# First-layer quads turned on TensorE at the start, the first layer in two PSUM banks, side products of 272 columns, and new steps for the quads

### What is the reference?

```python
# layer 0: per sample, W and b chosen by a session id
h   = gelu(einsum('bct,bch->bht', x * channel_mask, W_sess[ids]) + b_sess[ids])   # 128 -> 256
x1  = x + (einsum('bht,hs->bst', h, W2) + b2) * time_mask                         # 256 -> 128
# layer 1: a dense 2048 x 2048 product and a gated low-rank one
base   = einsum('btd,od->bto', x1, W)
logits = einsum('btd,ed->bte', x1, Wr) + 5.0 * one_hot(ids)                       # 8 experts
gates  = softmax over the two largest logits, 0 elsewhere
lora   = einsum('bter,bte,eor->bto', einsum('btd,erd->bter', x1, A), gates, B)    # rank 16 each
out = x1 + base + 2.0 * lora
```

### Which lines change?

- From group 2 on, the head and the rest of a side weight lie side by side, and one matmul of 272 columns replaces two of 136; sample 0 sums in `side_ps`, sample 1 in a bank of its own, `spare_ps`, and VectorE adds the two halves (`keep_side`, on ScalarE before). In groups 0 and 1 sample 0 does this and sample 1 keeps its three matmuls.
- `hidden_ps` (two banks) and `delta_ps` become two banks, `layer0_ps`, used in turn; the two halves of `hidden` stand two tiles apart.
- Quads 8 to 45 (group 0's second half, group 1, 14 of group 2) are turned by four TensorE transposes into `spare_ps` and copied by ScalarE, where VectorE's block transposes turned them; later quads stay on VectorE, at other steps.
- The quads' steps are listed: from group 2 on `layer0_out` and the first half of `hidden` fall on the tiles that end a sum (15, 31, 47, 63, 81, 99, 117). GpSimd's sums for the later groups are spread over four steps.

```diff
-def quad_step(q):
-    return int(4 + 5.4 * (q - FIRST_QUADS)) if q < 27 else 111 + 5 * (q - 27)
-def next_quad_step(q):
-    return int(6 + 7.2 * q)
+FIRST_QUAD_STEPS = [4, 10, 15, 20, 25, 31, 37, 42, 48, 53, 59, 65, 71, 76, 82, 87, 93, 99, 107, 112, 117, 122, 127, 133]
+QUAD_STEPS = [9, 15, 25, 31, 41, 47, 57, 63, 69, 75, 81, 87, 93, 99, 111, 117]
+LAST_TURNED = 2 * QUADS + 14
+READING = {30, 31, 32, 33, 83, 84, 85, 98, 99, 100, 101, 117, 118, 119, 0, 1}
+def turning_steps(q):
+    free = [n for n in range(QUAD_STEPS[q] + 11, 2 * N) if n % N not in READING]
+    return free[0:8:2]
...
-        hidden_ps = [ctx.enter_context(nc.psum_tensor(f"hidden_ps{h}", [P, CHUNK], F32)) for h in range(HALVES)]
-        delta_ps = ctx.enter_context(nc.psum_tensor("delta_ps", [P, CHUNK], F32))
+        layer0_ps = [ctx.enter_context(nc.psum_tensor(f"layer0_ps{h}", [P, CHUNK], F32)) for h in range(HALVES)]
+        spare_ps = ctx.enter_context(nc.psum_tensor("spare_ps", [P, CHUNK], F32))
...
+        def layer0_bank(q, use):
+            return layer0_ps[(q + use) % 2]
+        def side_place(g, t):
+            if known(g, 0) or known(g, 1):
+                return side_ps[:, 2 * t * SIDE:(2 * t + 2 - t) * SIDE], t == 0
+            return (side_ps if t == 0 else spare_ps)[:, 0:2 * SIDE], True
...
# ScalarE
+            def copy_turned(g, q):
+                number, c, t = quad_no(g, q), q // CHUNKS, q % CHUNKS
+                sc.wait_ge(quad_turned, number - FIRST_QUADS + 1)
+                wait_overwritten(sc, g, c, t // 2)
+                nc.scalar.copy(x1t[:, c, t * CHUNK:(t + 1) * CHUNK], spare_ps[:]).then_inc(x1t_ready, 1)
...
-                    for group, q in quads_at(g, n, 9):
-                        delta_out(group, q)
-                    for group, q in quads_at(g, n, 2):
-                        gelu(group, q, HALVES)
+                    for group, q in quads_at(g, n, 7):
+                        delta_out(group, q, layer0_bank(q, 2))
+                    for h in range(HALVES):
+                        for group, q in quads_at(g, n, 2 + 2 * h):
+                            gelu(group, q, h, layer0_bank(q, h))
+                            act_heads(group, q, h)
+                    for group, q in pe_turns_at(g, n, 15):
+                        copy_turned(group, q)
...
# VectorE
+            def keep_side(g, half):
+                ve.wait_ge(side_summed, 2 * g + half + 1)
+                for t in range(PAIR):
+                    place, apart = side_place(g, t)
+                    if apart:
+                        nc.vector.tensor_copy(kept[:, t], place[:, SIDE:2 * SIDE]).then_inc(kept_step, 1)
+                        ve.wait_ge(kept_step, side_places_apart(g, half, t))
+                        nc.vector.tensor_tensor(kept[:, t], kept[:, t], place[:, 0:SIDE], ALU.add).then_inc(kept_ready, 1)
+                    else:
+                        nc.vector.tensor_copy(kept[:, t], place[:, 0:SIDE]).then_inc(kept_ready, 1)
...
-                    for group, q in quads_at(g, n, 2):
-                        act_rests(group, q, ())
-                    for group, q in quads_at(g, n, 9):
+                    for h in range(HALVES):
+                        for group, q in quads_at(g, n, 3 + 2 * h):
+                            act_rests(group, q, h)
+                    for group, q in quads_at(g, n, 8):
                         mask(group, q)
-                    for i in range(P // BLOCK):
-                        for group, q in quads_at(g, n, 11 + 3 * i):
-                            if q % 2 == 1:
-                                turn_pair(group, q, i)
+                    for group, q, i in ve_turns_at(g, n):
+                        turn_pair(group, q, i)
...
# TensorE
+            def turn_quad(g, q):
+                pe.wait_ge(x1t_ready, quad_no(g, q))
+                pe.wait_ge(x1_ready, quad_no(g, q) + 1)
+                for a in range(CHUNK // P):
+                    turned = nc.tensor.transpose(spare_ps[:, a * P:(a + 1) * P], piece_of(q)[:, a * P:(a + 1) * P],
+                                                 ident[:])
+                turned.then_inc(quad_turned, 1)
...
-                    last = product(side_ps[:, t * SIDE:(t + 1) * SIDE], left[:, m % X_SLOTS, 0, t, k % 2 * P:k % 2 * P + P],
-                                   left[:, m % X_SLOTS, 1, t, k % 2 * P:k % 2 * P + P], side[:, 0, side_tile + k],
-                                   side[:, 1, side_tile + k], begins and t == 0,
-                                   ends_here and t == PAIR - 1)
+                    if apart:
+                        nc.tensor.matmul(place, left_hi, side[:, side_tile + k].rearrange("p a n -> p (a n)"), start=starts,
+                                         stop=False, skip_group_check=True)
+                    else:
+                        nc.tensor.matmul(place, left_hi, heads, start=starts, stop=False, skip_group_check=True)
+                        nc.tensor.matmul(place, left_hi, rests, start=False, stop=False, skip_group_check=True)
+                    last = nc.tensor.matmul(place[:, 0:SIDE], left_lo, heads, start=False, stop=ends_here,
+                                            skip_group_check=True)
...
                 for n in range(n_tiles(g)):
                     tile(g, n)
-                    for group, q in quads_at(g, n, 0):
-                        hidden(group, q)
                     for group, q in quads_at(g, n, 6):
-                        layer0_out(group, q)
+                        layer0_out(group, q, layer0_bank(q, 2))
+                    for h in range(HALVES):
+                        for group, q in quads_at(g, n, 2 * h):
+                            hidden(group, q, h, layer0_bank(q, h))
+                    for group, q in pe_turns_at(g, n, 13):
+                        turn_quad(group, q)
```

More of the change, by code:

```diff
@@ L364, in quads_at @@
             out_ = []
[L365 to L369, removed]
+            if known(g, 0) or known(g, 1):
+                base = 0 if known(g, 0) else N_FIRST
+                out_ += [(q // QUADS, q % QUADS) for q, step in enumerate(FIRST_QUAD_STEPS, FIRST_QUADS)
+                         if step + offset - base == n]
@@ L370, in quads_at, with turned_by_pe @@
             else:
-                out_ += [(g, q) for q in range(QUADS) if next_quad_step(q) + offset - N == n]
+                out_ += [(g, q) for q, step in enumerate(QUAD_STEPS) if step + offset - N == n]
             if not known(g, 0) and not is_last(g):
-                out_ += [(g + 1, q) for q in range(QUADS) if next_quad_step(q) + offset == n]
+                out_ += [(g + 1, q) for q, step in enumerate(QUAD_STEPS) if step + offset == n]
             return out_
+        def turned_by_pe(g, q):
+            return isinstance(g, int) and (g < 2 or (g == 2 and QUADS * g + q < LAST_TURNED))
@@ new lines, in pe_turns_at, with ve_turns_at @@
+        def pe_turns_at(g, n, offset):
+            return [(group, q) for group, q in quads_at(g, n, offset)
+                    if (known(g, 0) or known(g, 1)) and turned_by_pe(group, q)]
+        def ve_turns_at(g, n):
+            if known(g, 0) or known(g, 1):
+                return []
+            out_ = [(g, q, i) for q in range(1, QUADS, 2) for i, step in enumerate(turning_steps(q)) if step - N == n]
+            if not is_last(g):
+                out_ += [(g + 1, q, i) for q in range(1, QUADS, 2) for i, step in enumerate(turning_steps(q)) if step == n]
+            return out_
@@ new lines, in rows_free_at @@
+        def rows_free_at(g, n):
+            if known(g, 0) or known(g, 1):
+                out_ = quads_at(g, n, 16 + SP_AHEAD)
+                return [(group, q) for group, q in out_ if q % CHUNKS == CHUNKS - 1 and turned_by_pe(group, q)]
+            out_ = [(g, q) for q in range(CHUNKS - 1, QUADS, CHUNKS) if turning_steps(q)[-1] + 1 + SP_AHEAD - N == n]
+            if not is_last(g):
+                out_ += [(g + 1, q) for q in range(CHUNKS - 1, QUADS, CHUNKS)
+                         if turning_steps(q)[-1] + 1 + SP_AHEAD == n]
+            return out_
@@ L380, in slices_at, with side_places_apart @@
             return out_
+        def side_place(g, t):
+            if known(g, 0) or known(g, 1):
+                return side_ps[:, 2 * t * SIDE:(2 * t + 2 - t) * SIDE], t == 0
+            return (side_ps if t == 0 else spare_ps)[:, 0:2 * SIDE], True
+        def side_places_apart(g, half, t):
+            if known(g, 0) or known(g, 1):
+                return 2 * g + half + 1
+            return 4 + PAIR * (2 * (g - 2) + half) + t + 1
         def quad_no(g, q):
@@ L399, in quarter_of, with wait_overwritten @@
             return x1t[:, PAIR * row:PAIR * (row + 1), HALF * column + at.start:HALF * column + at.stop]
+        def wait_overwritten(engine, g, c, second):
+            if known(g, 0):
+                return
+            if known(g, 1):
```

(105 more changed lines are left out.)

56 lines of the change are left out of this document (23 added, 33 removed).

### Where does the old version spend its time?

One profiled execution on the slowest core, in us unless ns is written; L12 is line 12 of the kernel. 1 busy time (PEld: TensorE's weight loads), 2 busy tenths in 40 slices (PEclk: granted clock), 3 DMA queues, 4 the chain that ended last, 5 costly groups with the idle time before them and its releaser, 6 DMA issues.

```text
span 2103.9 us, 29795 instructions
## 1 busy us (share of the span) xinstructions
PE 1941.3 (92%) x8992; PEld 1594.3 (76%) x8992; DVE 1640.2 (78%) x2798; ACT 999.6 (48%) x1783; POOL 647.7 (31%) x455
## 2 busy tenths in 40 slices
PE   6888697897989899999999999999999999999999
PEld 4776476676768678878788778877788787887887
DVE  7899889978888787786877778776977778877534
ACT  5554454644654445544554445544444344543332
POOL 4654454234122162114321152213421152222200
PEclk9999899898989999999999999999999999999999
DMA  4666666676888756867667866777578766777877
GB/s 143 225 226 220 231 235 223 202 261 197 268 267 279 269 168 233 274 225 241 211 216 243 273 198 221 255 245 258 169 236 271 240 218 224 226 233 252 257 257 256
DMA packets 173822, 491.62 MB, mean 234 GB/s; under 512 B 19794, under 2 KB 24018, under 8 KB 165330
## 3 DMA queue, kind: packets, MB, share of 16 engines
q1 hardware_dynamic: 173650, 489.52, 69.5%
HBM read 407.13 MB, written 82.31 MB: 233 GB/s over the span
## 4 chain that ended last, share of the span: by engine, by line
PE 66%; DVE 20%; DMA 5%; issue 5%; ACT 3%; SPq 1%; DVEq 0%; POOL 0%; ACTq 0%
PE main_ps L1078 16%; PE main_ps L1080 16%; PE main_ps L1079 16%; DVE right L828 6%; DVE x1t L905 4%; DVE act_lo L828 3%; PE side_ps L1079 2%; PE delta_ps L1078 2%; PE side_ps L1080 2%; DMA raw<-w 2%; PE delta_ps L1080 2%; PE delta_ps L1079 2%; PE hidden_ps L1078 2%; PE hidden_ps L1080 2%; PE hidden_ps L1079 2%
## 5 line engine op out<-in xcount | busy, mean ns | idle before, releaser
L1078 PE MATMUL main_ps<-right,left 128*128 128x512 f32 x1824 | 739.4, 405 | 56.0 <-DVE acc L922 45.3
L726 ACT CAST right<-raw 128x512 fp32r<-128x512 f32 x616 | 379.6, 622 | 808.4 <-PE main_ps L1080 527.8
L1080 PE MATMUL main_ps<-right,left 128*128 128x512 f32 x1824 | 720.5, 395 | 0.0
L1079 PE MATMUL main_ps<-right,left 128*128 128x512 f32 x1824 | 719.9, 395 | 0.0
L828 DVE TENSOR_TENSOR right<-raw,right 128x512 fp32r<-128x512 f32 x616 | 503.3, 826 | 201.9 <-ACT right L726 198.9
L592 POOL TENSOR_TENSOR rows<-rows,masked 128x512 f32<-128x512 f32 x128 | 193.4, 1511 | 966.3 <-DVE masked L862 966.3
L1078 PEld LDWEIGHTS main_ps<-right,left 128*128 128x128 f32 x1824 | 348.2, 191 | 132.4 <-DVE acc L922 35.3
L905 DVE STREAM_TRANSPOSE x1t<-rows 32x256 f32<-32x256 f32 x960 | 418.3, 436 | 35.3 <-POOL rows L592 11.8
L1080 PEld LDWEIGHTS main_ps<-right,left 128*128 128x128 f32 x1824 | 347.2, 190 | 77.0
L1079 PEld LDWEIGHTS main_ps<-right,left 128*128 128x128 f32 x1824 | 349.3, 191 | 64.0
L828 DVE TENSOR_TENSOR act_lo<-act,act_hi 128x512 fp32r<-128x512 f32 x256 | 189.0, 779 | 173.5 <-ACT act_hi L708 173.3
(11 more groups left out here) (76 smaller groups left out, 2225.6 us busy)
## 6 DMA issues: line engine op xcount, KB each, us to landing
right<-right_kept SPq DMA_DIRECT2D x360, 512.0 KB, 5.2
raw<-w SPq DMA_DIRECT2D x320, 256.0 KB, 4.0
raw<-right_sums SPq DMA_DIRECT2D x256, 256.0 KB, 4.5
out<-acc SPq DMA_DIRECT2D x64, 512.0 KB, 8.0
rows<-x SPq DMA_DIRECT2D x31, 1024.0 KB, 7.7
right_kept<-right SPq DMA_DIRECT2D x60, 512.0 KB, 3.9
sums<-w SPq DMA_DIRECT2D x16, 1024.0 KB, 5.7
right_sums<-sums SPq DMA_DIRECT2D x16, 1024.0 KB, 5.5
```

The costliest lines, as they stand in the source:

```text
L726: nc.scalar.copy(right[:, n % W_SLOTS, 0], raw[:, raw_slot(g, n)]).then_inc(w_hi_ready, 1)
L1078: nc.tensor.matmul(out_, left_hi, right_hi, start=start, stop=False, skip_group_check=resumed)
L1079: nc.tensor.matmul(out_, left_hi, right_lo, start=False, stop=False, skip_group_check=resumed)
L1080: return nc.tensor.matmul(out_, left_lo, right_hi, start=False, stop=stop, skip_group_check=resumed)
```

### How fast was the old version?

| | |
|---|---|
| time, median of 3 runs | 2108.53 us (2108.3 to 2109.17) |
| time of the profiled execution | 2105.74 us, its span 2103.9 us |
| TensorE matmul | 1941.3 us busy, 92%, 8992 instructions |
| VectorE | 1640.2 us, 78% |
| ScalarE | 999.6 us, 48% |
| GpSimd | 647.7 us, 31% |
| granted TensorE clock, mean | 0.968 |
| DMA | 491.62 MB, mean 234 GB/s |
| chain that ended last | PE 66%, DVE 20%, DMA 5%, issue 5%, ACT 3% |
| side products, `side_ps` | 1536 matmuls, median 272 to 276 ns each |

### Did it help?

New time over old: 0.940, so faster.

The changed kernel takes 1980.97 us (median of 4 runs, 1980.44 to 1985.68) against 2108.46 us (2108.30 to 2109.17): ratio 0.940, 95% interval 0.9383 to 0.9416. It is 127.5 us faster (the profiled spans, 2103.9 and 1978.6, differ by 125.3), where 81 were forecast; the time lies 4 us under the range.

The account below looks back on a forecast made before the run. TensorE was taken to bound the kernel from group 2 on, with VectorE setting the pace as much in groups 0 and 1. Side products 41, waits 15 and start 25 sum to 81 us, so 2028 us, range 1985 to 2075.

Parts of the forecast that it names:

- Side products: One 272-column matmul for two of 136 saves 0.09 us each: 35 us in groups 2 to 7, 6 in 0 and 1.
- Waits in the later groups: Groups 2 to 7: layer-0 matmuls at the ends of sums cover TensorE's waits for VectorE's evictions, credited 15 us.
- The start: Groups 0 and 1: with VectorE relieved, 50 us of TensorE's idle time goes, less 25 for transposes: 25 us net.
- the transposes that TensorE gets: Groups 0 and 1: 152 transposes move to TensorE, bounded at 16 to 35 us, counted as 25 us lost.
- VectorE's relief: Turns of 19 pairs of quads leave VectorE: 304 block transposes, 132 us; TensorE's idle time in groups 0 and 1 falls 50.
- The rival: Hidden's later second half makes TensorE wait 0.9 us in each of 120 quads, 108 us: about 2136 us; chance slower 0.05.

### Why was the prediction right in direction and too small?

**The outcome.** The kernel became 127.5 us faster, where 81 were forecast. The main cause is that TensorE waits less in the start (from group 0's first gated turn to group 2's): its idle time there fell by 56.9 us, and with the waits went some 26 us that the matmuls after them had lost to a lower clock. The second is the wide side products, 42 us over the whole kernel. Three parts of the change made this. Undone singly in the changed kernel, the new steps of the quads (the first layer's pieces) are worth 67 us, the turns on TensorE 44 and the 272-column side products 42. That is 153; undone together they are worth 135, because they share waits, and the rest of the change costs 7.5. By place: 78.1 us came from the start and 47.4 from the later groups.

**Side products: right.** Forecast were 35 us in groups 2 to 7 and 6 in groups 0 and 1. With two 136-column matmuls in place of each 272-column one the kernel lost 36.2 and 5.9. The arithmetic was spacing, not duration: the records of 136-column matmuls last 272 to 276 ns but start 0.105 us apart. A step's side products went from 0.63 to 0.43 us. The page of the Trainium skill "TensorE: Matmul & The Clock Gate", section "Back-to-back issue gap", says that the spacing of matmuls is set by the weight load and the matmul together; the spacing seen here, more than the 136 columns' share of a 512-column matmul's 0.23 us (0.06), is in line with that.

**Waits in the later groups: near in size, but not by the steps alone.** 15 us were credited to layer-0 matmuls at the ends of sums, which should cover waits for evictions. The later groups gained 47.4 us, 36.2 of them by the side products, so 11.2 are left, and TensorE's waits for VectorE's evictions there did fall, from 35.6 to 17.5 us. But the new steps put into the kernel before gained nothing there (1297.9 us against 1296.0), while with the old steps put back the changed kernel lost 40.0. Two other parts of the change make the difference. With the new banks and offsets but narrow side matmuls, the new steps took 20.7 us off the later groups (1305.4 to 1284.7). The wide matmuls bring the rest: at the old steps they cut TensorE's busy time by 34.7 us and the length by only 16.8, as waits for evictions and for the rests of the activations grew by 17.8; at the new steps they cut 39.4 and 36.2. Why the steps need the new banks and offsets was not taken apart.

**The start: the step that failed.** The prediction netted 25 us there beside the side products' 6: 50 us of idle time to go, less 25 for the transposes that TensorE gets. The start gained 78.1, 47 more. Idle time was nearly right: it fell by 56.9 us. What was wrong is TensorE's busy time, which was to rise by 19 us (25 for transposes less 6) and fell by 21.2. The clock was left out of the sum, though the prediction quoted it at 0.91: in a wait of 4.33 us the granted clock fell to 0.50, that is 1.2 GHz, and the matmuls after the wait came 0.43 us apart instead of 0.23 until it was back. Over the start that cost about 33.8 us before and 7.7 after, so 26 us came back by the clock (an estimate, busy time x (1 - clock) over stretches of 2 us). That the waits drive it was shown with TensorE's program left as it was: leaving out most of VectorE's early turns in the kernel before lowered idle time by 29.1 us and the busy time of the same matmuls by 12.1, at a clock of 0.95 instead of 0.92. The transposes were also priced too high: four of them take 0.36 us and delay the next matmul by some 0.09, so 0.45 for a quad, 17 us for 38 quads instead of 25, and 15 of them in the start. So of the 47 us that the forecast for the start lacked, 26 are the clock, 10 the transposes and 7 more idle time gone; some 4 us of busy time stay open.

**Who ended the waits.** The prediction gave the start's gain to VectorE's relief alone. Its sign and part of its size are right: with the turns back on VectorE the start is 42.5 us longer, and with most of them left out of the kernel before it is 41.2 shorter. The new steps, to which it gave nothing in the start, are worth 23.7 us there in the kernel before and 29.4 in the changed one; in the kernel before they took TensorE's waits for ScalarE's evictions from 26.1 to 3.6 us. The turns' 42.5, the steps' 29.4 and the side products' 5.9 make 77.7, close to the start's 78.1, but partly by luck: undone together the three are worth 73.4 there, and what is left of the change another 4.7.

One feeder was overlooked. ScalarE waited 24.0 us in the start for loads of the next rows of x, and one such load of 7.66 us stands in the chain behind the 4.33 us wait told above. The changed kernel issues these loads five tiles earlier in groups 0 and 1, as its turns end earlier. In the start, ScalarE waited 12.5 to 24.6 us for them in all four kernels with the load at its old place, and not at all in the four with the load three or five tiles earlier. With most of VectorE's early turns left out and the load at its old place these waits stayed, so less work on VectorE alone doesn't end them. What the earlier load is worth in time was not tried by itself.

**The rival: there, but small.** The second half of the first layer comes two tiles later, and its rests might have made TensorE wait 0.9 us in each of 120 quads. Such waits are there: 32.0 us in 19 places in the start, where the kernel before has 7.7, and 4.3 in the later groups, not 108. With the three parts undone, so that the two banks and the later second half stand nearly alone, they are 56.0 and 9.9 us, and the kernel took 2115.26 us, 7.5 more than before (interval of the ratio 1.0018 to 1.0048): in the start these waits stand in the place of others, as TensorE's idle time there is 86.1 us against 91.1 before. What each of the pieces left there costs was not taken apart.

### What carries over to other kernels?

Where TensorE waits for some microseconds at a time, price each wait at more than its length: in this kernel's start 91.1 us of idle time brought about 34 more in slow matmuls (in its later groups, with no wait above 3.2 us, 36.4 brought about 7), so a change that takes waits away gives back both. A saving on the busiest engine is paid out only as far as its feeders keep up: 39 us less TensorE work shortened the later groups by 36 us with the quads' steps at the ends of sums, and 35 less by 17 without. Undo the parts of a change singly, and once all together: where the singles add up to more than all of them together, they share waits. Where a wait names an engine, follow it further back: here a load stood behind GpSimd.

### What was not expected of the hardware?

- Four 128x128 float32 transposes on TensorE took 0.36 us, from 97.95 to 98.31, 0.09 each, less than the 0.105 us between 136-column matmuls. The matmul after them (of 272 columns) took 0.21 us to the next, where the same one later on took 0.12 (100.35 to 100.47). The timeline of the changed kernel there:

```profile
97.95 0.60 PE L1185 MATMUL spare_ps<-ident,rows 128*128 128x128 f32 x4
98.31 0.38 PE L1227 MATMUL side_ps<-side,left 128*128 128x272 f32 x1
98.52 0.23 PE L1232 MATMUL side_ps<-side,left 128*128 128x136 f32 x1
...
100.35 0.29 PE L1227 MATMUL side_ps<-side,left 128*128 128x272 f32 x1
100.47 0.23 PE L1232 MATMUL side_ps<-side,left 128*128 128x136 f32 x1
```

- A 272-column matmul started 0.06 us after the 136-column one before it, and the next 136-column matmul came 0.13 and 0.18 us after the 272-column ones (1044.67 to 1044.80, 1044.86 to 1045.04).
- The clock's loss went roughly with the idle time of the start (both in us): 24 to 34 for 62 to 91 in the kernel before, its two variants, the kernel with all three parts undone and the one with the turns back on VectorE; 19 for 49 with the old steps; 8 for 34 in the changed kernel, and 11 for 29 in the one with 136-column side matmuls.
